# Edge network of a graph kernel: steps of two edge groups, operations of 1024 columns, edge weights loaded already spread over the partitions

## The edit

- A step handles a pair of groups. ScalarE and VectorE operate on 1024 columns at once (`eaT`, `h1`, `tw`, `efw`, `h`), with two banks of PSUM each for the first layer, the second layer and the messages.
- A pair's stages lie in steps s (transposes and first layer), s+1 (second layer), s+2 (messages) and s+3 (sums). In a step TensorE's order is transposes, sums of three pairs back, messages of two pairs back, first layer of this pair, second layer of the pair before.
- The edge weights are loaded from HBM to all 128 partitions by a broadcast DMA (`ew`), and sigmoid reads them there; the split of the weights in bf16 parts, their store and load, and the `psB` products are gone.
- The first eight groups, not five, gather rows of `x`. Their indices come straight from `src` by DMA. Four of them are multiplied as four more blocks of the table, four in the first steps. From then on the gathers take their indices from `src_e`, with one wait per pair; the ring still holds 8 groups.
- VectorE compares with window ids that are the same for all groups; the ids of a group are shifted by its least node beforehand. Sums and counts of a group are added in one operation; ScalarE copies the sums out of PSUM first.
- Relu works in place on `h`, and `pre` is gone. At the end the last pair is taken tile by tile, and the last block's counts, products and layer norm are started piece by piece.

The diff, cut to its core:

```diff
+XCH = 2
+RING = 4
+PAIR = 2
+PE2 = PAIR * GE
+EF_LAG, MSG_LAG, H_LAG, SUM_LAG, ADD_LAG, SUPER_LAG = 1, 2, 3, 3, 4, 6
+RAW, RAW_BEFORE = 8, 4
...
+    PAIRS = G // PAIR
+    BODY = 4
+    SLOTS = PAIR * BODY
...
-    RAW = BODY - 3
...
+    JOBS = BLOCKS + [(P, BT)] * RAW_BEFORE
...
+        eaT = sb("eaT", [P, 2, PAIR * 2 * P])
+        h1 = sb("h1", [P, 2, PE2])
+        tw = sb("tw", [P, 2, PE2])
+        efw = sb("efw", [P, 2, PE2])
+        gathered = sb("gathered", [P, SLOTS, GE])
+        h = sb("h", [P, SLOTS, GE])
...
-        psB = psum("psB", [P, GE])
...
+            def load_weights_of(slot, start):
+                sp.dma_start(ew[slot][:, :, :].rearrange("p g e -> p (g e)"),
+                             edge_weight[bass.ds(start, SE)].rearrange("(a e) -> a e", a=1).to_broadcast([P, SE]))\
+                    .then_inc(ew_in[slot], 16)
...
+            def gather_rows(to, rows, index, landed):
+                pool.indirect_dma_start(to, None, rows, bass.IndirectOffsetOnAxis(index, 0)).then_inc(landed, 16)
+            for g in range(RAW):
                 for t in range(TILES):
-                    pool.indirect_dma_start(
-                        gathered[:, place, t * C:(t + 1) * C], None, rows,
-                        bass.IndirectOffsetOnAxis(idx[:, place, t:t + 1], 0)).then_inc(gather_in[place], 16)
-            pool.wait_ge(idx_ready, BODY)
-            for place in range(BODY):
-                if place == RAW:
-                    wait_table(pool)
-                gather_group(place, x if place < RAW else table)
-                    pool.wait_ge(pre_ready, g - (BODY - 1))
+                    gather_rows(raw_rows[g][:, t * C:(t + 1) * C], x, raw_e[:, g, ORDER[t]:ORDER[t] + 1], raw_in[g])
+            pool.wait_ge(src_e_ready, 2)
+            wait_table(pool)
+            for p in range(RAW // PAIR, PAIRS):
+                if p >= RAW // PAIR + BODY:
+                    pool.wait_ge(pre_ready, p - (BODY - 1))
                     pool.nop(nofuse=True)
-                    pool.wait_ge(idx_ready, g + 1)
-                    pool.nop(nofuse=True)
-                    gather_group(place, table)
+                for q in range(PAIR):
+                    for t in range(TILES):
+                        if p < PAIRS - 1:
+                            landed = gather_in[p % BODY]
+                        else:
+                            landed = last_gather_in[0 if q == 0 else 1 + t]
+                        gather_rows(gathered[:, p % BODY * PAIR + q, t * C:(t + 1) * C], table,
+                                    src_e[:, p * PAIR + q, t:t + 1], landed)
...
+                    if k == TILE + 1:
+                        low["now"] = lowest_of(ACT_ENGINE, i)
+                    finish_one(act, blocks, low["now"], lambda b: copy_tiles((k - TILE - 1) * 2), False)
+                if live(i, k, H_LAG):
+                    at = g % BODY * PAIR
+                    if g < PAIRS - 1:
+                        act.wait_ge(pre_ready, g + 1)
+                        relu(h[:, at:at + PAIR, :].rearrange("p q e -> p (q e)")).then_inc(h_ready, 1)
...
+                    nc.scalar.activation(
+                        tw[:, s % 2, :].rearrange("c (o i m) -> c o i m", o=2, i=2),
+                        ew[s // 2 % 2][:, s % 2 * PAIR:(s % 2 + 1) * PAIR, :]
+                        .rearrange("c q (p i o) -> c o i (q p)", i=2, o=2),
+                        ACT.Sigmoid, bias=bt_c[:, :], scale=wt_c[:, :]).then_inc(tw_ready, 1)
...
+                s = i * BODY + k
...
+                if raw and 1 <= k < 3:
+                    raw_product(2 * k - 1)
+                if raw and k < 2:
+                    raw_transposes(2 * k)
+                if live(i, k, 0):
+                    wait(pe, eaT_ready, s)
+                    if k % 2 == 0:
+                        pe.wait_ge(ea_in[k // 2], i * 16 + 16)
+                    for q in range(PAIR):
+                        for a in range(2):
+                            mm = nc.tensor.transpose(psT[:, (a * PAIR + q) * P:(a * PAIR + q + 1) * P],
+                                                     ea[k // 2][:, k % 2 * PAIR + q, a * P:(a + 1) * P], ident[:, :])
+                    mm.then_inc(eaT_ps, 1)
+                if raw and k < 2:
+                    raw_product(2 * k)
+                    raw_transposes(2 * k + 1)
+                sums_step(i, k, s)
+                if live(i, k, MSG_LAG):
+                    g = s - MSG_LAG
...
+                    pe.wait_ge(efw_ready, g + 1)
+                    for q in range(PAIR):
+                        for t in range(TILES):
+                            of = slice((t * PAIR + q) * P, (t * PAIR + q + 1) * P)
+                            mm = nc.tensor.matmul(psM[:, q, t * P:(t + 1) * P], efw[:, (k - MSG_LAG) % 2, of],
+                                                  wn1[:, 1, :], start=True, stop=True)
+                    mm.then_inc(msg_ps, 1)
+                if live(i, k, 0):
+                    pe.wait_ge(eaT_ready, s + 1)
                     for a in range(2):
+                        mm = nc.tensor.matmul(psH[:, a, :], we1[a * F:(a + 1) * F, :],
+                                              eaT[a * F:(a + 1) * F, k % 2, :], start=True, stop=True)
                     mm.then_inc(h1_ps, 1)
...
+                if live(i, k, EF_LAG):
+                    for r in range(2):
+                        mm = nc.tensor.matmul(psE[:, r, :], we2[:, :], h1[:, (k - EF_LAG) % 2, r * GE:(r + 1) * GE],
+                                              start=True, stop=True)
+                    mm.then_inc(ef_ps, 1)
...
+                            rows = gathered[:, at, :]
+                            dve.wait_ge(gather_in[place], (i - 1 if k < MSG_LAG else i) * (16 * TILES * PAIR))
+                        make_pre(h[:, at, :], psM[:, :, :], rows).then_inc(pre_ready, 1)
```

More of the change, by code:

```diff
@@ L135, in gnn_kernel @@
         ea = [sb(f"ea{i}", [P, SG, TILES * F]) for i in range(2)]
[L136 to L146, removed]
+        ew = [sb(f"ew{i}", [P, SG, GE]) for i in range(2)]
@@ L153, in gnn_kernel @@
[L153 to L165, removed]
@@ L166, in gnn_kernel @@
-        psB = psum("psB", [P, GE])
[L167 to L175, removed]
+        table_sb = ([h1[:, b // 2, b % 2 * GE:(b % 2 + 1) * GE] for b in range(RING)] + [tw[:, 0, 0:GE]]
+                    + [gathered[:, b, :] for b in range(SLOTS)])
@@ new lines, in gnn_kernel @@
+        raw_rows = ([h[:, SLOTS - RAW_BEFORE + g, :] for g in range(RAW_BEFORE)]
+                    + [raw_own[:, g, :] for g in range(RAW - RAW_BEFORE)])
+        raw_pairs = [h[:, 4:6, :], h[:, 6:8, :], raw_own[:, 0:2, :], raw_own[:, 2:4, :]]
+        xT = efw[:, :, :].rearrange("p a (b t n) -> p (a b) t n", b=2, t=BT)
+        staged_sums, staged_counts = staged_own[:, 0, :], staged_own[:, 1, :]
+        y_rows = staged_own[:, 2, :].rearrange("p (t c) -> p t c", c=C)
+        psH = psum("psH", [P, 2, GE])
@@ L190, in gnn_kernel @@
[L190 to L197, removed]
@@ L205, in gnn_kernel, with __init__ @@
+        staged, lowest_step, mean_var_ready = sem("staged"), sem("lowest_step"), sem("mean_var_ready")
+        end_ps, end_y = sem("end_ps"), sem("end_y")
+        mean_var = sb("mean_var", [P, BT + 1, 2])
+        var, half, rstd, shift = (sb(n, [P, BT + 1]) for n in ("var", "half", "rstd", "shift"))
+        bits = sb("bits", [P, BT + 1], I32)
         class Room:
-            def __init__(self, name, rows, n, free, bank, sums, counts, y, x_at):
+            def __init__(self, name, rows, n, at, free, bank, sums, counts, y, x_at):
@@ L211, in __init__ @@
                 self.rows, self.bank, self.sums, self.counts, self.y, self.x_at = rows, bank, sums, counts, y, x_at
[L212 to L215, removed]
+                self.at = at
+                self.stats = sb(f"{name}_stats", [rows, n, 6])
@@ L281, in main_loop @@
                 checked[engine] = True
-                step(0, BODY - 1)
-                with eng.Fori(1, TURNS) as i:
+                for k in range(BODY):
+                    step(1, k)
+                    finish(1, k)
+                held.clear()
+                with eng.Fori(2, TURNS) as i:
                     for k in range(BODY):
@@ L286, in main_loop @@
                         finish(i, k)
-                for k in range(BODY):
-                    step(TURNS, k)
-                    finish(TURNS, k)
+                held.clear()
+                for s in range(PAIRS, STEPS):
+                    step(s // BODY, s % BODY)
+                    finish(s // BODY, s % BODY)
                 eng.nop(nofuse=True)
@@ L292, in main_loop @@
                 checked[engine] = False
[L293 to L300, removed]
-                eng.nop(nofuse=True)
[L302 to L316, removed]
+                held.clear()
+                held.update(before)
+                for s in range(BODY, STEPS):
+                    step(s // BODY, s % BODY)
```

(283 more changed lines are left out.)

791 lines of the change are left out of this document (366 added, 425 removed).

## The program it belongs to

```python
ef  = relu(edge_attr @ We1 + be1) @ We2 + be2          # edge_attr: 106250 x 64, We1: 64 x 128, We2: 128 x 128
ef  = ef * sigmoid(edge_weight[:, None] @ Wt + bt)
msg = relu(concat([x[src], ef], 1) @ Wn1 + bn1) @ Wn2 + bn2   # Wn1: 256 x 128, Wn2: 128 x 128
out = segment_sum(msg, dst, num_segments=6250)
y   = layernorm(x + (out + x))                         # over the 128 features, eps 1e-5
```

## Where the time went without the edit

| what | value |
|---|---|
| time, median of 3 runs | 1099.19 us (1099.18 to 1100.26) |
| the profiled execution: its own time / its span | 1098.15 us / 1096.3 us |
| PE busy | 947.8 us (86%) |
| POOL (GpSimd) busy | 803.3 us (73%) |
| DVE (VectorE) busy | 668.2 us (61%) |
| PEld (weight loads, overlapped) | 638.8 us (58%) |
| ACT (ScalarE) busy | 490.6 us (45%) |
| DMA | 95.90 MB, mean 87 GB/s |
| chain of waits, by engine | POOL 62%, issue 20%, PE 12%, DMA 3%, DVE 2% |

### One profiled run, no edit

One profiled execution on the slowest core, in us unless ns is written; L12 is line 12 of the kernel. 1 busy time (PEld: TensorE's weight loads), 2 busy tenths in 40 slices (PEclk: granted clock), 3 DMA queues, 4 the chain that ended last, 5 costly groups with the idle time before them and its releaser, 6 DMA issues.

```text
span 1096.3 us, 20360 instructions
## 1 busy us (share of the span) xinstructions
PE 947.8 (86%) x5619; PEld 638.8 (58%) x5620; DVE 668.2 (61%) x1818; ACT 490.6 (45%) x914; POOL 803.3 (73%) x842
## 2 busy tenths in 40 slices
PE   5799999888888889888888888889988889998873
PEld 5566677555556556555556555566555556665653
DVE  7546666656656566566656656657555665566664
ACT  3445554444544444443444444544544354454431
POOL 6577777777777777777777777777777777777770
PEclk9899999999999999999999999989999998899995
DMA  7723332322322323223223232223332232232220
GB/s 200 218 74 91 93 93 74 102 73 72 103 73 75 100 73 93 82 73 93 83 75 90 82 93 74 83 73 92 83 93 73 74 102 74 71 101 73 73 63 20
DMA packets 63073, 95.90 MB, mean 87 GB/s; under 512 B 15787, under 2 KB 44250, under 8 KB 62950
## 3 DMA queue, kind: packets, MB, share of 16 engines
q0 software_dynamic: 26624, 54.58, 18.9%
q1 hardware_dynamic: 33626, 36.36, 10.7%
q10 hardware_dynamic: 2700, 3.53, 0.9%
HBM read 87.37 MB, written 7.04 MB: 86 GB/s over the span
## 4 chain that ended last, share of the span: by engine, by line
POOL 62%; issue 20%; PE 12%; DMA 3%; DVE 2%; POOLq 1%; SPq 0%; ACT 0%; DVEq 0%; ACTq 0%
POOL gathered L465 62%; PE psE L686 3%; PE psM L704 2%; PE psA L720 2%; PE psH L673 2%; DMA dst_rows<-in_dst 1%; PE psB L680 1%; DMA spans_dram<-span_i 1%; PE psT L666 1%; PE psM L707 0%; DMA t_parts<-t_split 0%; POOLq L483 0%; POOLq L485 0%; PE psX L693 0%; DMA tp<-t_parts 0%
## 5 line engine op out<-in xcount | busy, mean ns | idle before, releaser
L465 POOL DMA_INDIRECT gathered<-node_table,idx x812 | 775.0, 954 | 255.4 <-issue 252.7
L531 ACT ACTIVATE h<-pre 128x512 f32<-128x512 f32 x208 | 131.0, 630 | 523.1 <-DVE pre L971 522.8
L704 PEld LDWEIGHTS psM<-wn,efw 128*128 128x128 f32 x1664 | 215.3, 196 | 221.4 <-issue 221.1
L704 PE MATMUL psM<-wn,efw 128*128 128x128 f32 x1664 | 238.2, 286 | 82.0 <-DVE pre L971 80.9
L971 DVE TENSOR_TENSOR pre<-psM,gathered 128x512 f32<-128x512 f32 x203 | 139.7, 688 | 240.6 <-issue 236.9
L686 PE MATMUL psE<-h,we 128*128 128x512 f32 x416 | 238.0, 654 | 6.5 <-DVE efw L951 4.9
L720 PE MATMUL psA<-onehot,h 128*128 128x64 f32 x1664 | 216.3, 274 | 3.5 <-ACT h L531 1.4
L720 PEld LDWEIGHTS psA<-onehot,h 128*128 128x128 f32 x1664 | 208.6, 197 | 6.6 <-issue 5.0
L951 DVE SCALAR_TENSOR_TENSOR efw<-psE,be_c,tw 128x512 f32<-128x512 f32 x208 | 155.0, 745 | 67.3 <-PE psE L686 55.7
L520 ACT ACTIVATE tw<-psB,bt_c,wt_c 128x512 f32<-128x512 f32 x208 | 161.8, 778 | 3.1 <-PE psB L680 3.1
L673 PE MATMUL psH<-eaT,we 64*128 64x256 f32 x832 | 147.7, 431 | 4.4 <-ACT h L516 4.4
(11 more groups left out here) (93 smaller groups left out, 412.8 us busy)
## 6 DMA issues: line engine op xcount, KB each, us to landing
ea<-in_edge_attr SPq DMA_DIRECT2D x52, 512.0 KB
gathered<-node_table,idx POOLq DMA_INDIRECT x812
x_sb<-in_x SPq DMA_DIRECT2D x4, 768.0 KB, 14.7
out_y<-x_sb ACTq DMA_DIRECT2D x12, 256.0 KB
node_table<-gathered SPq DMA_DIRECT2D x6, 256.0 KB, 6.4
tp<-t_parts SPq DMA_DIRECT2D x52, 12.0 KB
node_table<-pre SPq DMA_DIRECT2D x3, 256.0 KB, 6.1
node_table<-table_own SPq DMA_DIRECT2D x3, 256.0 KB, 4.1
```

What stands on the lines that cost most here:

```text
L465: pool.indirect_dma_start(gathered[:, place, t * C:(t + 1) * C], None, rows, bass.IndirectOffsetOnAxis(idx[:, place, t:t + 1], 0)).then_in ...
L531: nc.scalar.activation(h[:, (k - 3) % BODY, :], pre[:, (k - 3) % 2, :], ACT.Relu).then_inc(h_ready, 1)
L704: mm = nc.tensor.matmul(psM[:, at], efw[:, (k - 3) % 2, at], wn1[:, 1, :], start=True, stop=not raw(i, k - 3))
```

## A guess before measuring

GpSimd's gathers were taken as the bound: start near 52 us, 999 us for 800 table gathers, about 5 us waiting, last start near 1055, 22 us end: span 1077, plus 1.9 to 2.9, so 1079 us; range 1068 to 1092.

## Timing with the edit

New time over old: 0.9966, so close to no change.

The changed kernel takes 1096.31 us (median of 16 runs, 1091.14 to 1098.75), the kernel before 1099.18 us beside it (16 runs): a ratio of 0.9966, 95% interval 0.9956 to 0.9977. So 0.3% faster, where 1.8% was forecast. The profiled execution took 1098.18 us, near the upper end of its kernel's runs.

What follows compares the result with a forecast made beforehand.

Steps and rivals of the forecast that it cites:

- GpSimd's gathers set the end, not TensorE.: From the first table gather on: GpSimd's gathers bound the kernel; TensorE needs 3.95 us a group against some 5.0 for four gathers.
- 12 table gathers fewer save 15 us.: Gathers from the table: three more groups gather from `x`, so 12 table gathers less at 1.249 us each, 15 us.
- About 5 us of waiting for the ring's first places.: Start of the table gathers: GpSimd waits about 5 us for the first free places of the ring of gathered rows.
- The prediction's case against itself: At the start: first steps come 15 us later, then hold up the ring another 10 us, near 1104 us; slower had 0.08.
- A pace of 1.249 us per gather.: Table gathers: one every 1.249 us, from (1021.2 - 8.6) / 811 before the change; 800 of them take 999 us.
- a slowing by VectorE's longer operations: Gathers beside VectorE: a 2% slowing by a longer operation would cost 20 us, leaving the time about level; no separate chance.
- The first table gather near 52 us.: Start: first raw gather at 7 to 9 us, 32 raw gathers end near 52 us, when the table should be ready.
- An end of 22 us after the last gather's start.: End of the kernel: 22 us after the last gather's start, taken tile by tile, where 25.8 us followed before.

## Afterwards

### Why the prediction was wrong

The forecast was 1079 us, from the number of table gathers, their pace, their start, a short hold and a shorter end. The measured time is 1096.3 us. **The main cause: what the change saved, 15.1 us by 12 fewer gathers, 5.7 us at the end and 1.4 us at the start, was given back by the gathers themselves, 11.4 us in one hold at 88 us, when the ring of gathered rows was full, and 10.9 us in the profiled execution because each gather took some 14 ns longer, most of it held beside VectorE's wider one-hot compare.** With a longer ring alone the changed kernel went from 0.9966 to 0.9864 of the time before. With the one-hot compare alone replaced by an equally long operation with one SBUF input, which leaves out the sums per node, it went to 0.9872; with both to 0.9756, which is beyond what was forecast.

The forecast was a span of 1077 us, and 1096.4 us were measured. Of the 19.4 us between them the pace of the gathers makes +19.0 (1.2728 us in place of 1.249, 799 times), the hold at the ring +6.4, the earlier start -4.1 and the shorter end -1.9. The step that failed is the pace, and after it the hold.

- *GpSimd's gathers set the end, not TensorE.* Right, but for the start, where the gathers waited for TensorE's work on the raw groups. TensorE's mean granted clock fell from 0.965 to 0.871 between the profiles and the span stayed; what a longer ring, and a one-input operation in the compare's place, took off the gathers' row came off the time.
- *12 table gathers fewer save 15 us.* The term was right, but not what it is worth. A raw group (one that gathers rows of `x`) is one more group that TensorE must finish ahead of the first table rows. With six raw groups, 8 table gathers more, the kernel took 0.9964 of the time before, no more than with eight.
- *About 5 us of waiting for the ring's first places.* This term was mis-sized: it measured 11.4 us. The four pairs of the ring were full at 88.9 us, and the first place came free only after the addition that starts at 98.6 us, behind four raw pairs. In the steps before, TensorE needed 7.6 to 10.9 us a pair from messages to messages; I had not counted its way through them. The prediction's case against itself had this mechanism, raw products ahead of a ring of only four pairs; its other half, a start 15 us later, did not come.
- *A pace of 1.249 us per gather.* This step failed, in two parts. First a reading: the 8.6 us of waiting for indices were taken out of the stretch from the first table gather to the last, but most of them lie ahead of it. POOL's waits before (total, times, longest):

```profile
POOL gathered L465 <- issue: 258.5, 822, 8.3
POOL gathered L465 <- DVE idx L789: 8.6, 9, 6.1
```

  One of the nine is 6.1 us long, before the first raw gather; the other eight are 0.3 us each, as any gap of issue. The pace before was 1.259 us, and 800 x 0.010 is 8 us of the forecast. Then the pace itself rose to 1.273 us. The prediction named a slowing by VectorE's longer operations, as a case apart that would cost 20 us for 2%; it came to 1.1% and 10.9 us. The one-hot compare went from 427 ns on 256 columns to 685 ns on 512. 3 of the 14 ns are in the median gather of that execution (947 ns against 944); the other runs of the changed code show a median of 944, and a mean of 962 to 964 with the compare, which is a pace of 1.267 to 1.269 us and a cost of 6 to 8 us, not 10.9. Without the compare the mean is 950 to 951. The kernel before has such holds too, beside its compares of 427 ns (5.2 us in all), so taking the compare away gives back a little more than the change had lost: 1.255 us per gather.
- *The first table gather near 52 us.* Better than forecast: 47.9 us. The raw gathers ran from 3.1 us on, not from 7 to 9, at 1.26 us each, not 1.4, and POOL then waited 4.9 us for the table.
- *An end of 22 us after the last gather's start.* Close: 20.1 us, where it was 25.8 before.

The Trainium skill, page "SBUF — State Buffer", section "Who interferes with whom", says that a VectorE instruction with two SBUF inputs contends with a GpSimd instruction that reads SBUF, that whichever is issued first has the shared ports for its whole length, and that a reduce on this chip never contends. The runs agree: the mean fell from 962 to 968 ns with the compare to 950 ns when a reduce took its place. The same section reports that `tensor_tensor` did not stall DMAs in its probe; these gathers, which take their indices from SBUF, were held, by up to 0.74 us (1.69 us in place of 0.95).

What stays open: the raw groups' steps lost time at the start of the loops (a gap of 2.27 us in PE at 72.67 us, two pairs' messages in 3.7 us in place of 2.0), and how much of the hold comes from there was not separated. Nor was it tried how much of the rest of the holding is the two 0.29 us adds per pair. That the median fell by 2.9 us while the two profiled spans are equal fits a pace that differs between executions, 1.273 us in the changed kernel's profile and 1.267 to 1.269 us in the others with the compare, but was not shown.

### What to carry to other kernels

Where a queue of gathers is the bound, count three things: how many, how long each beside the other engines' operations, and whether the ring lets them run on; saving some at the start can be worth nothing if the consumer's backlog there is longer than the ring, as eight raw groups were worth no more than six here. Widening an operation off the path can lengthen the path, if it holds up what is on it: before widening a VectorE operation beside GpSimd's gathers, look whether both its inputs lie in SBUF. And check where in time a sum of waits lies before taking it out of a stretch.

### What the runs showed of the hardware

Of the 55 gathers, indirect DMAs on GpSimd, that started while a VectorE compare with both inputs in SBUF ran, 48 were held, 43 of the 55 ending 0.82 us after the compare; the longest hold was 0.74 us, for a 0.68 us compare and the 0.28 us add behind it. And TensorE's mean granted clock was lower with the new order, 0.871 in place of 0.965, with PE busy 85% and 86% of the span. From PE's timeline after:

```profile
1061.51 2.00 PE L717 MATMUL psS<-onehot,h 128*128 128x64 f32 x16 [0.41 <-ACT h L530]
...
1070.88 3.68 PE L717 MATMUL psS<-onehot,h 128*128 128x64 f32 x16 [3.81 <-ACT h L530]
```

After 0.41 us of idling the sums took 2.00 us at a granted clock of 1.00 (2.4 GHz), after 3.81 us 3.68 us at 0.50 (1.2 GHz). Working on pairs gathers TensorE's waits into fewer and longer ones: between 100 and 1050 us 28 of them are over 2.5 us, and none was before. Once past the hold it cost the gathers nothing that shows: their 11 later waits at the ring are 0.3 us each, as any gap of issue. What the stretches at 0.50 ahead of the hold cost was not separated.
